# A five-layer gated graph network with residual and layer norm: new slot tables for the VectorE side work, and one norm chain for ranks 5 to 10

### What does this kernel compute?

```python
def _gru_cell(m, h, w_ih, w_hh, b_ih, b_hh):
    gi = m @ w_ih.T + b_ih
    gh = h @ w_hh.T + b_hh
    i_r, i_z, i_n = jnp.split(gi, 3, axis=-1)
    h_r, h_z, h_n = jnp.split(gh, 3, axis=-1)
    r = jax.nn.sigmoid(i_r + h_r)
    z = jax.nn.sigmoid(i_z + h_z)
    n = jnp.tanh(i_n + r * h_n)
    return (1.0 - z) * n + z * h

A = (adj != 0).astype(x.dtype)
h = x
for l in range(weight.shape[0]):          # 5 layers
    m = jnp.einsum('bnd,de->bne', h, weight[l])
    agg = jnp.einsum('bij,bid->bjd', A, m)
    h = _gru_cell(agg, h, w_ih, w_hh, b_ih, b_hh)
return _layernorm(x + h * mask[..., None])   # over the 128 features, eps 1e-5
```

### What does the change do?

- norm stages, adjacency, exponents and sigmas all stand between aggregate_low (g_lo) and candidate (the sum P_in + t_sb) in VectorE's slot. Before, adjacency and the first two norm stages stood ahead of reset_hidden (t_sb), exponents, sigmas and two more norm stages behind new_state.
- CHAIN gives two norm stages to a slot, seven slots a chain, instead of four in each of four slots. Ranks 5 to 10 are one batch with one chain (slots 65 to 71) instead of two batches with two chains (slots 59 to 65 and 66 to 69); ranks 0 to 4 have theirs in slots 43 to 49, not 51 to 54.
- largest, spread, peaks, exponents, products, start, adjacency and the turning back of ranks 0 to 4 get earlier slots.
- normalize: ranks 0 to 4 in slots 50 to 58 (before, 55 to 64), ranks 5 to 10 in slots 72 to 79 (before, 66 to 73 held the last 24 columns).
- Two waits of TensorE on P_T's earlier users are taken out or merged, and the queue of loads and stores has one slot more for the last early store.

```diff
--- before.py
+++ after.py
@@ -83,37 +83,37 @@
 
     BATCHES = [(0, 1), (1, 2), (2, 5), (5, 8), (8, 11), (11, 14), (14, 16)]
     BATCH_OF = [b for b, (t0, t1) in enumerate(BATCHES) for _ in range(t0, t1)]
-    LARGEST = {8: 5, 9: 6, 10: 7, 11: 8, 14: 9, 15: 10, 27: 11, 28: 12, 29: 13, 31: 14, 32: 15}
-    SPREAD = {11: 3, 16: 4, 34: 5, 39: 6}
-    PEAKS = {12: 3, 17: 4, 36: 5, 41: 6}
-    EXPS = {12: 3, 17: 4, 36: 5, 41: 6}
-    SIGMAS = {13: 3, 18: 4, 37: 5, 42: 6}
-    PRODUCTS = {15: 3, 20: 4, 39: 5, 44: 6}
-    START = {17: 5, 18: 6, 19: 7, 21: 8, 22: 9, 23: 10, 40: 11, 41: 12, 45: 13, 46: 14, 50: 15}
-    ADJACENCY = {0: 2, 1: 3, 2: 4, 13: 5, 14: 6, 15: 7, 16: 8, 18: 9, 19: 10, 31: 11, 32: 12, 33: 13, 34: 14, 37: 15}
+    LARGEST = {8: 5, 9: 6, 10: 7, 11: 8, 14: 9, 15: 10, 19: 11, 20: 12, 21: 13, 22: 14, 23: 15}
+    SPREAD = {11: 3, 16: 4, 22: 5, 24: 6}
+    PEAKS = {12: 3, 17: 4, 23: 5, 25: 6}
+    EXPS = {12: 3, 17: 4, 23: 5, 25: 6}
+    SIGMAS = {13: 3, 18: 4, 24: 5, 26: 6}
+    PRODUCTS = {15: 3, 20: 4, 27: 5, 28: 6}
+    START = {15: 5, 17: 6, 19: 7, 21: 8, 22: 9, 23: 10, 29: 11, 32: 12, 35: 13, 38: 14, 41: 15}
+    ADJACENCY = {0: 2, 1: 3, 2: 4, 9: 5, 10: 6, 11: 7, 14: 8, 15: 9, 16: 10, 27: 11, 28: 12, 31: 13, 33: 14, 34: 15}
     FOLD = {2: 2, 4: 3, 6: 4}
     FOLD_HIGH = {3: 2, 5: 3, 7: 4}
     FOLD_LOW = {4: 2, 6: 3, 8: 4}
 
 
-    TURN = {26: 0, 31: 1, 36: 2, 41: 3, 46: 4, 51: 5, 53: 6, 55: 7, 57: 8, 59: 9, 61: 10}
+    TURN = {26: 0, 29: 1, 32: 2, 35: 3, 38: 4, 51: 5, 53: 6, 55: 7, 57: 8, 59: 9, 61: 10}
     TURN_EARLY = {77: 11, 78: 12, 79: 13}
-    UNSCALE = {27: (0, (0, 1)), 28: (0, (2, 3)), 32: (1, (0, 1)), 33: (1, (2, 3)), 37: (2, (0, 1)), 38: (2, (2, 3)),
-               42: (3, (0, 1)), 43: (3, (2, 3)), 47: (4, (0, 1)), 48: (4, (2, 3))}
+    UNSCALE = {27: (0, (0, 1)), 28: (0, (2, 3)), 30: (1, (0, 1)), 31: (1, (2, 3)), 33: (2, (0, 1)), 34: (2, (2, 3)),
+               36: (3, (0, 1)), 37: (3, (2, 3)), 39: (4, (0, 1)), 40: (4, (2, 3))}
     for _rank, _slot in ((5, 52), (6, 54), (7, 56), (8, 58), (9, 60), (10, 62)):
         UNSCALE[_slot] = (_rank, (0, 1, 2, 3))
     UNSCALE_LATE = {77: 11, 78: 12, 79: 13}
-    RESIDUAL = {29: 0, 34: 1, 39: 2, 44: 3, 49: 4, 53: 5, 55: 6, 57: 7, 59: 8, 61: 9, 63: 10, 78: 11, 79: 12, 80: 13}
-    STATS = {30: 0, 35: 1, 40: 2, 45: 3, 50: 4, 54: 5, 56: 6, 58: 7, 60: 8, 62: 9, 64: 10}
-
-    NORM_BATCHES = [(0, 5), (5, 8), (8, 11), (11, 14), (14, 16)]
+    RESIDUAL = {29: 0, 32: 1, 35: 2, 38: 3, 41: 4, 53: 5, 55: 6, 57: 7, 59: 8, 61: 9, 63: 10, 78: 11, 79: 12, 80: 13}
+    STATS = {30: 0, 33: 1, 36: 2, 39: 3, 42: 4, 54: 5, 56: 6, 58: 7, 60: 8, 62: 9, 64: 10}
+
+    NORM_BATCHES = [(0, 5), (5, 11), (11, 14), (14, 16)]
     NORM_BATCH_OF = [b for b, (r0, r1) in enumerate(NORM_BATCHES) for _ in range(r0, r1)]
-    CHAIN = {51: (0, 0), 52: (0, 4), 53: (0, 8), 54: (0, 12), 59: (1, 0), 61: (1, 4), 63: (1, 8), 65: (1, 12),
-             66: (2, 0), 67: (2, 4), 68: (2, 8), 69: (2, 12)}
+    CHAIN = {43: (0, 0), 44: (0, 2), 45: (0, 4), 46: (0, 6), 47: (0, 8), 48: (0, 10), 49: (0, 12),
+             65: (1, 0), 66: (1, 2), 67: (1, 4), 68: (1, 6), 69: (1, 8), 70: (1, 10), 71: (1, 12)}
     CHAIN_STAGES = 14
     NORMALIZE = {}
-    _counts = {55: 1, 56: 3, 57: 1, 58: 3, 59: 1, 60: 3, 61: 1, 62: 3, 63: 1, 64: 3,
-               66: 3, 67: 3, 68: 3, 69: 3, 70: 3, 71: 3, 72: 3, 73: 3}
+    _counts = {50: 3, 51: 3, 52: 3, 53: 1, 54: 3, 55: 1, 56: 3, 57: 1, 58: 2,
+               72: 3, 73: 3, 74: 3, 75: 3, 76: 3, 77: 4, 78: 3, 79: 2}
     _next = 0
     for _slot, _count in _counts.items():
         NORMALIZE[_slot] = range(_next, _next + _count)
@@ -289,7 +289,7 @@
                 load_adjacency(t)
             for step in range(SPLIT):
                 to_nodes(step)
-            for s in range(END):
+            for s in range(END + 1):
                 if s + SPLIT < STEPS:
                     to_nodes(s + SPLIT)
                 if s in LOAD_X:
@@ -334,11 +334,10 @@
                 t = RANKED[rank]
                 pe.wait_ge(s_h, done(FINAL[t]))
                 if rank == 0:
-                    pe.wait_ge(s_peaks, 5)
+                    pe.wait_ge(s_peaks, 7)
                 elif rank in (12, 14):
                     pe.wait_ge(s_glo, done(STEPS - 2 if rank == 12 else STEPS - 1))
                 else:
-                    pe.wait_ge(s_peaks, min(7, 5 + (rank > 1) + (rank > 2)))
                     pe.wait_ge(s_unscaled, {13: 12, 15: 13}.get(rank, rank))
                 for b in range(PER_TILE):
                     mm = nc.tensor.transpose(graph(turn_bank(rank), b), graph(hT[t], b), ident[:, :])
@@ -388,7 +387,6 @@
                         pe.wait_ge(s_ulo, LAYERS)
                     else:
                         pe.wait_ge(s_peaks, SPREAD[s])
-                        pe.wait_ge(s_unscaled, sum(slot < s for slot in TURN))
                     spread(P_T, SPREAD[s])
                 if s in TURN:
                     turn(TURN[s])
@@ -708,23 +706,27 @@
             for s in range(END):
                 if s >= 1:
                     minus_change(s - 1)
-                if s in ADJACENCY:
-                    adjacency(ADJACENCY[s])
                 if s in FOLD_LOW:
                     fold_low(P_T, FOLD_LOW[s])
                 if s in PEAKS:
                     peaks_of(P_T, PEAKS[s])
                 if s in STATS:
                     row_stats(STATS[s], (0, 1))
-                if s in CHAIN:
-                    batch, first = CHAIN[s]
-                    for i in (first, first + 1):
-                        norm_stage(batch, i)
                 reset_hidden(s)
                 if s + 1 < STEPS:
                     aggregate_low(s + 1)
                 else:
                     row_stats(12, (0, 1, 2, 3))
+                if s in ADJACENCY:
+                    adjacency(ADJACENCY[s])
+                if s in EXPS:
+                    exponents(EXPS[s])
+                if s in SIGMAS:
+                    sigmas(SIGMAS[s])
+                if s in CHAIN:
+                    batch, first = CHAIN[s]
+                    for i in (first, first + 1):
+                        norm_stage(batch, i)
                 candidate(s)
                 if s >= 1:
                     new_state(s - 1)
@@ -732,16 +734,8 @@
                     row_stats(11, (0, 1, 2, 3))
                 if s in LARGEST:
                     largest(LARGEST[s])
-                if s in EXPS:
-                    exponents(EXPS[s])
-                if s in SIGMAS:
-                    sigmas(SIGMAS[s])
                 if s in STATS:
                     row_stats(STATS[s], (2, 3))
-                if s in CHAIN:
-                    batch, first = CHAIN[s]
-                    for i in range(first + 2, min(first + 4, CHAIN_STAGES)):
-                        norm_stage(batch, i)
             minus_change(END - 1)
             new_state(END - 1)
             row_stats(13, (0, 1, 2, 3))
```

### What did one profiled run look like?

How to read it: one execution, slowest core, us unless ns; L and a number is a source line. 1 busy time by engine, 2 the same in 40 slices (tenths; PEclk the granted TensorE clock), 3 DMA queues, 4 the chain that set the end, 5 groups by cost and what they waited for, 6 DMA issues and landing times.

```text
span 397.0 us, 6872 instructions
## 1 busy us (share of the span) xinstructions
PE 366.8 (92%) x2173; PEld 188.1 (47%) x2173; DVE 344.0 (87%) x658; ACT 287.9 (73%) x492; POOL 242.7 (61%) x265
## 2 busy tenths in 40 slices
PE   2599999999999999999999999999999999999940
PEld 1255555554445555555555555545554444555520
DVE  7767778999987779989999878998999999787796
ACT  2577767767879677776787888778777666867743
POOL 1465544556566546574674747559877678875453
PEclk9699999999999999999999999999999999999975
DMA  8755445554456455565432233222343344545004
GB/s 242 151 115 125 107 107 121 132 119 107 108 120 145 108 112 129 132 96 122 85 72 54 54 69 66 55 53 55 80 82 82 84 87 91 110 106 105 3 1 132
DMA packets 119251, 38.95 MB, mean 98 GB/s; under 512 B 85680, under 2 KB 119088, under 8 KB 119216
## 3 DMA queue, kind: packets, MB, share of 16 engines
q1 hardware_dynamic: 119216, 38.52, 45.5%
HBM read 13.34 MB, written 4.19 MB: 44 GB/s over the span
## 4 chain that ended last, share of the span: by engine, by line
PE 67%; DVE 21%; issue 6%; ACT 3%; DMA 1%; DVEq 0%; SPq 0%; ACTq 0%
PE P_r L315 6%; PE P_r L316 6%; PE P_r L317 6%; PE P_z L317 6%; PE P_z L316 6%; PE P_z L315 6%; DVE t_sb L542 4%; PE P_hn L315 3%; PE P_agg L327 3%; PE P_agg L329 3%; PE P_hn L316 3%; PE P_hn L317 3%; PE P_in L315 3%; PE P_in L317 3%; PE P_in L316 3%
## 5 line engine op out<-in xcount | busy, mean ns | idle before, releaser
L778 POOL TENSOR_TENSOR e_sb<-z_sb,hT 128x512 f32<-128x512 f32 x80 | 101.8, 1273 | 108.6 <-ACT z_sb L425 108.4
L783 POOL TENSOR_TENSOR h_parts<-hT,h_parts 128x512 f16<-128x512 f32 x80 | 94.0, 1175 | 33.5 <-ACT h_parts L455 33.3
L425 ACT ACTIVATE z_sb<-P_z,bias_rz,scale 128x512 f32<-128x512 f32 x80 | 62.3, 779 | 56.8 <-PE P_z L317 56.3
L542 DVE SCALAR_TENSOR_TENSOR t_sb<-P_hn,scale,r_sb 128x512 f32<-128x512 f32 x80 | 59.8, 748 | 30.3 <-ACT r_sb L434 29.4
L439 ACT ACTIVATE P_in<-P_in,columns_sb,scale 128x512 f32<-128x512 f32 x80 | 59.7, 746 | 23.6 <-DVE P_in L548 23.6
L527 DVE SCALAR_TENSOR_TENSOR P_in<-z_sb,P_in 128x512 f32<-128x512 f32 x80 | 55.3, 691 | 13.1 <-ACT P_in L439 12.8
L434 ACT ACTIVATE r_sb<-P_r,bias_rz,scale 128x512 f32<-128x512 f32 x80 | 62.3, 779 | 5.9 <-PE P_r L317 4.5
L534 DVE SCALAR_TENSOR_TENSOR hT<-P_in,scale,e_sb 128x512 f32<-128x512 f32 x80 | 59.2, 740 | 0.1
L553 DVE TENSOR_TENSOR g_lo<-P_agg,g_hi 128x512 f16<-128x512 f32 x80 | 54.3, 679 | 1.6 <-ACT g_hi L446 1.6
L548 DVE TENSOR_TENSOR P_in<-P_in,t_sb 128x512 f32<-128x512 f32 x80 | 55.0, 688 | 0.0
L455 ACT CAST h_parts<-hT 128x512 f16<-128x512 f32 x80 | 48.8, 610 | 0.1
(11 more groups left out here) (108 smaller groups left out, 725.4 us busy)
## 6 DMA issues: line engine op xcount, KB each, us to landing
hT<-in_xT SPq DMA_DIRECT2D x16, 256.0 KB, 3.1
adj_sb<-in_adj SPq DMA_DIRECT2D x16, 256.0 KB, 3.9
nodes<-in_x SPq DMA_DIRECT2D x16, 256.0 KB, 3.1
out_h<-nodes SPq DMA_DIRECT2D x16, 256.0 KB, 2.5
h_nodes<-h_parts SPq DMA_TRANSPOSE x80, 3.1
w_sb<-in_w_T SPq DMA_DIRECT2D x1, 384.0 KB, 3.5
wT_sb<-in_weightT SPq DMA_DIRECT2D x1, 320.0 KB, 4.8
columns_sb<-in_columns SPq DMA_DIRECT2D x1, 35.0 KB, 4.8
```

Source lines behind the costliest of these rows:

```text
L425: nc.scalar.activation(z_sb[step % 2][:, :], P_z[:, :], ACT.Sigmoid, bias=column(bias_rz, 1), scale=scale_col(step, OUT)).then_inc(s_zsig, 1)
L542: nc.vector.scalar_tensor_tensor(out=t_sb[step % 2][:, :], in0=P_hn[:, :], scalar=scale_col(step, BHN), in1=r_sb[step % 2][:, :], op0=ALU. ...
L778: nc.gpsimd.tensor_tensor(e_sb[step % 2][:, :], z_sb[step % 2][:, :], hT[TILE[step]][:, :], ALU.mult).then_inc(s_e, 1)
L783: nc.gpsimd.tensor_tensor(lo(h_parts[buf(step)]), hT[TILE[step]][:, :], hi(h_parts[buf(step)]), ALU.subtract).then_inc(s_hlo, 1)
```

### What were the times without the change?

| | before |
|---|---|
| median of 3 runs | 399.4 us (398.93 to 400.52) |
| profiled execution, its own time | 398.8 us |
| its span in the profile | 397.0 us |
| TensorE (PE) busy | 366.8 us, 92% |
| VectorE (DVE) busy | 344.0 us, 87% |
| ScalarE (ACT) busy | 287.9 us, 73% |
| GpSimd (POOL) busy | 242.7 us, 61% |
| PE busy from 20 to 260 us | 239.7 us of 240 |
| PE busy in 220 to 260, 260 to 300, 300 to 340 us | 40.00, 38.89, 38.07 us of 40 |
| DVE busy in the same stretches | 34.97, 37.23, 38.35 us of 40 |

### Faster or slower?

| | before | after |
|---|---|---|
| median of 4 runs | 399.16 us (398.38 to 400.52) | 393.77 us (393.60 to 394.54) |
| profiled execution, its span | 397.0 us | 392.0 us |
| DVE busy | 344.0 us | 317.6 us |
| PE busy | 366.8 us | 364.1 us |
| from the start of the last slot's t_sb to the end of the span | 18.75 us | 18.75 us |

What follows compares the result with a forecast made beforehand. TensorE was taken to bound the main loop, with VectorE ending its gaps. 399.4 - 4.7 (waits removed) + 0.4 (given back at the end) = 395.1 us, plus 0.4 for waits that stay: 395.5 us, range 393.8 to 398.6.

Steps and rivals of the forecast that it cites:

- the waits for t_sb: Main loop: P_hn matmuls wait on VectorE because norm stages are queued ahead of t_sb; all 4.7 us taken as removed.
- the nine listed: Profile rows between 260 and 340 us: nine times the P_hn matmuls wait for t_sb, 3.2 us in all.
- The 0.4 us I kept for waits that stay: Allowance added to the 395.1 us sum for waits the change would not remove, giving 395.5 us.
- two GpSimd operations as the cause of the stretch: Ahead of t_sb: a 12-column norm stage took 1.06 us because it ran beside GpSimd's state_low and the normalising behind it.
- the 0.51 us of idle time from which I priced one wait: Around 298 us: starts 0.90 us apart against 0.22, 0.51 called idle, so about 0.17 hidden; nine times that is 1.5.
- The place lies before keep_part starts: Behind g_lo in an undisturbed slot: stages come before GpSimd's keep_part starts, so they were expected to be short.
- The 0.4 us to be given back at the end: Slot 79: the last two normalisings stand ahead of residual and keep_part, which start about 0.4 us later.
- the two terms given back or left: Two additions to the forecast: 0.4 us for the later residual and keep_part in slot 79, 0.4 for waits that stay.
- The strongest other side: Stages behind g_lo meet keep_part; each of 14 chain slots loses 0.52 us, time 402.4 us; slower given 0.07.

### Why was the prediction right?

**The main cause.** VectorE's norm stages are tiny (0.14 to 0.20 us undisturbed), but one that starts while GpSimd runs one of its 128x512 operations is held until that ends. Before, the stages stood ahead of t_sb, where GpSimd computes the low part of a state, and one in each chain slot took 0.73 to 1.17 us; in four slots GpSimd's residual held a second one, for 1.13 to 1.20 us. Once the 1.15 us by which VectorE runs ahead were used up, TensorE waited for t_sb. These late starts add up to 5.1 us in the trace of before and to none after, and the time fell by 5.4 us, from 399.16 to 393.77. That GpSimd does the holding was shown by halving the columns of its low-part operation for slots 50 to 79, with VectorE's queue unchanged: the stages beside it shrank to 0.30 to 0.68 us and the kernel took 394.36 us. The Trainium skill, page "SBUF — State Buffer", section "Who interferes with whom", has the same rule: VectorE and GpSimd share a port pair under an exclusive lock, which a VectorE instruction with two SBUF inputs needs, and which `tensor_scalar` can take in its 2-port modes. The traces agree: in all nine kernels held stages end 0.02 to 0.06 us after the GpSimd operation. In which mode the `tensor_scalar` stages ran, no trace here shows.

**What of the change does it.** Three parts together: the place behind g_lo, two stages a slot, and one chain for ranks 5 to 10. Alone, the place loses 4.3 us and the single chain gives 2.3 of the 5.4; two stages a slot alone was not run.

| kernel | us |
|---|---|
| before | 398.87 to 399.16 |
| only the new place (behind g_lo) | 403.12 |
| new place, two stages a slot, still three chains | 401.96 |
| new place, one chain for ranks 5 to 10, four stages a slot, all other new tables | 401.19 |
| only the new tables, stages ahead of t_sb | 397.76 |
| only the single chain, four stages a slot in the old places | 396.55 |
| new place, two stages a slot, one chain, all other tables old | 393.60 |
| after | 393.77 |

Behind g_lo there is room until GpSimd starts to multiply z by the state: in the kernel after 1.18 us in the first slot of each chain, and 0.56 in the last, as VectorE falls a little behind in each. Two stages (mostly 0.31 us) fit, and end 0.17 to 0.49 us before it starts. Four do not, and two do not either once a second chain shares slots with row statistics, residuals and normalising (which of these makes VectorE late was not tested apart). The single chain, behind them, keeps those slots apart, and with its stages still in the old place it already takes away three of the four chain slots with two held stages. Two stages a slot help only in the new place: ahead of t_sb each of the 14 chain slots still holds one stage (397.76 us), against 8 slots with four stages each (396.55 us). The earlier slots for adjacency, scales and turning back, most of the diff's lines, are worth nothing measurable.

**Point by point.**

- That the waits for t_sb come from norm stages stretched by GpSimd, and that the change takes them all away, held, except that 0.6 of the 5.1 us stood behind the adjacency mask, held in the same way. I put the waits at 4.7 us; the nine listed are 4.6, and two more late starts, each under 0.3 us, were too short to be listed as idle. The 0.4 us I kept for waits that stay was not needed.
- I named two GpSimd operations as the cause of the stretch, the low part of the state and the normalising behind it. The first was right. The normalising was not what made them long: with one chain for ranks 5 to 10 in the old place and no normalising beside it, stages still took 1.12 us. What I left out is GpSimd's residual: the 0.51 us of idle time from which I priced one wait stood behind two held stages, 1.07 us by the low part and 1.20 by the residual.
- "The place lies before keep_part starts" held, with a margin I had not sized: in the last chain slot the stages end only 0.17 us before it starts.
- The 0.4 us to be given back at the end did not arrive in the time. The last e_sb did hold the last state, which came 0.25 us later, but the statistics chain behind it waits for GpSimd's last residual in any case; from the last slot's t_sb to the end it is 18.75 us in both. This was the failing step: a delay was added to the sum without asking what ends last behind it.
- The forecast of 395.5 us was 1.7 too high, and 393.77 us lies at the lower end of my range (393.8 to 398.6). Of the 1.7 us, 0.8 are the two terms given back or left, 0.4 the size of the gain (4.7 against 5.1), 0.2 the later median of before (399.16 against 399.4), and 0.3 stay open. So the mechanism was right and the sum was short on one side only.
- The strongest other side, stages behind g_lo meeting GpSimd's multiply, is real: it is what four stages a slot (401.19 us with all else as in the kernel after, 403.12 with all else as before) do, near the 402.4 I had given it. The change escapes it by two stages a slot in slots with nothing else.

### What carries over to other kernels?

Price a small VectorE operation by what GpSimd does at that moment, not by its own length: 0.17 us became 1.2 here. Before moving such work, write down for each place what waits behind it, how much slack that has, and when the next GpSimd operation starts; then put in only as much as fits into the window, and only in slots where nothing else makes VectorE late. A part of a schedule change tried alone can lose although the whole gains, as the place did here by 4.3 us, so a trial of one part did not tell what it is worth in the whole.

### What did the runs show of the hardware?

- The holding goes by operation. Norm stages and the adjacency mask (SBUF in and out) were held: the mask took 0.41 to 1.41 us before, and 0.41 to 0.42 always after. The 128x512 reduction (0.67 to 0.69 us, all of them) and the row statistics (0.27 to 0.29 us each) never were, nor were the operations that read PSUM. The Trainium skill, same page and section, says that `tensor_reduce` never contends on this chip; the trace agrees.
- GpSimd's 128x128 scaling (normalising, one tensor input, 0.45 us each) holds too, but only until the one under way ends. At the end of both kernels six operations of the last chain start beside a run of six scalings; they take 0.32 to 0.40 us and each ends 0.01 to 0.03 us after a scaling does, against 0.17 once the run is over. Two more in that stretch took 0.15 and 0.17. This is about 1.2 us on the path that ends last, and the change leaves it there (an estimate: the sum of the six less 0.15 to 0.17 each). From the kernel after, VectorE and then GpSimd:

```profile
385.39 0.40 DVE L638 TENSOR_TENSOR newton<-newton,minus_half 128x8 f32<-128x8 f32 x1
...
386.26 0.17 DVE L636 TENSOR_TENSOR newton<-rstd 128x8 f32<-128x8 f32 x1
```

```profile
383.55 2.66 POOL L800 TENSOR_SCALAR nodes<-nodes,rstd,shift 128x128 f32<-128x128 f32 x6 [4.22 <-DVE shift L643]
```

- A held stage also costs by where it stands: one stage held for 1.2 us cost TensorE 0.33 us a slot ahead of t_sb, and up to 1.5 us a slot with two or four stages between g_lo and the sum (1.7 in the kernel with the place alone), where the tanh and the next state wait for it.
